# Scaling the softmax rows of a tile on two engines: the key row on VectorE, the four query rows on GpSimd

## The chip, the cores and the metric

The kernel runs on one core of a Trainium2 chip. The metric is device time in microseconds (us), and shorter is better. Five engines of the core matter here, and the profile abbreviates them: PE is TensorE (matmuls and transposes), with PEld for its weight loads; DVE is VectorE; ACT is ScalarE; POOL is GpSimd; SP only issues DMAs. Each engine runs its own instruction list in order, and an instruction waits on semaphores that other engines count up.

## The reference, cut to what matters

One transformer block: attention over 8 sequences of 512 tokens (16 query heads, 4 key/value heads, head size 128), and behind it a mixture of experts. The attention adds two branches, ordinary causal softmax attention on rotated queries and keys, and a gated linear recurrence on softmaxed features:

```python
qs = softmax(q, axis=-1); ks = softmax(k, axis=-1)      # over the 128 features of a head
gl = log_sigmoid(k) / 16
sq, sk = rotary(q), rotary(k)
S = S * exp(g_t)[..., None] + k_t[..., None] * v_t[..., None, :]   # recurrence with qs, ks, gl
o_gla = einsum('bhk,bhkv->bhv', q_t, S)
y = softmax(causal(sq @ sk^T * scale)) @ v
o = 0.5 * y + 0.5 * o_gla ;  out = o @ Wo
```

The change touches only how `qs` and `ks` get their division by the row sum.

## The kernel before, in words

`attention_phase` works through 32 units. A unit is one sequence and one key/value head with its four query heads. Each engine has a function `unit(c, b, g, prepare, more)`, written as a list of steps in a fixed order. `g` counts the key/value heads of sequence `b`. Unit `c` does two things at once: it attends with what the unit before prepared (scores, softmax, transposes, output, projection), and it prepares the features of the next unit. A head unit (`c` is None) only prepares; the last unit prepares nothing, so there are 32 preparations. The first seven sequences are a hardware loop, the eighth is written out behind it.

A preparation has four tiles of 128 tokens, one in each step `s` = 0 to 3 of a unit; `a` numbers them, 128 in all. For a tile:

- PE makes the products for four query heads and one key head (L774, L780), ACT copies them to `qk` (L373).
- DVE takes the maxima (L539) and multiplies by the cosines (L545); POOL multiplies by the sines (L253) and rotates (L265, L266).
- ACT makes the gate's logarithm and five exponentials into `soft`, four query rows and one key row of 128 features each, with their sums in `tot` (L390).
- DVE makes `gate` (L551) and, in `soften`, the reciprocal `inv_tot` (L556) and the scaling of all 640 columns of `soft` (L559), in place, which counts `soft_ready`.
- PE, in `turn_features` of the step after, transposes the rotated key (L790) and the softmaxed key (L791) and sums the gates. It waits there for `rot_ready`, `soft_ready` and `gate_ready` together.
- DVE copies the transposed key to `keys` (L565), POOL takes differences (L276, L279), ACT exponentiates them (L406), DVE and POOL multiply queries and keys by them (L572, L576, L285), POOL makes `k_rest` from the softmaxed key (L293).
- PE transposes the softmaxed queries only in `linear` (L809), behind the products of the next tile, and multiplies the local blocks in `chunk_local` (L823).

Between these stand the attention's steps: `row_max` (L517), the exponential on ACT (L352), `normalise` (L523, L525), `turn_probs` (L721), `diagonal` (L533), `attend` (L732, L735), `out_copy` on ACT (L364) and `out_low` on DVE (L598). The mask matmul L709 ends each score block. In units with `g` = 2 DVE also has the layer norm's `statistics` of the next sequence at the start of step 2 and its `refine` (L482 to L488, eight operations on 128x4) at the start of step 3; both stand right behind a `soften`.

The order of all this is written by hand, so no scheduler reacts to the change.

Of the kernel before, what the change touches and what calls it, by code (L numbers as in the profile page):

```python
# [6 lines left out]
P = 128  # L7
# [5 lines left out]
ALU = mybir.AluOpType  # L13
# [7 lines left out]
G = HEADS // KV  # L21
DH = 128
HALF = DH // 2
SEQ = 512
NT = SEQ // P
# [16 lines left out]
def attention_phase(nc, x, w_q, w_k, w_v, w_o, consts, x2):  # L42

    B = x.shape[0]
    QK = (G + 1) * DH
    with ExitStack() as ctx:
# [3 lines left out]
        def sem(name):  # L50
            return ctx.enter_context(nc.semaphore(name))
# [27 lines left out]
        soft = sb("soft", [P, QK])  # L79
        neg_top = sb("neg_top", [P, G + 1])  # L80
        tot = sb("tot", [P, G + 1])
        inv_tot = sb("inv_tot", [P, G + 1])
# [51 lines left out]
        exps_ready = sem("exps_ready")  # L134
        inv_ready = sem("inv_ready")
        rot_ready = sem("rot_ready")
        soft_ready = sem("soft_ready")
        keys_turned = sem("keys_turned")
        kr_t_ready = sem("kr_t_ready")
        keys_copied = sem("keys_copied")  # L140
# [105 lines left out]
        @block.gpsimd  # L246
        def _(pool):
            pool.wait_ge(loaded, ALL_LOADS)

            def rope_sines(a, i):  # L250
                pool.wait_ge(qk_ready, a + 1)
                pool.wait_ge(rot_ready, a)
                nc.gpsimd.tensor_tensor(parts[:, 1, :].rearrange("p (h d) -> p h d", d=HALF),  # L253
                                        qk[:].rearrange("p (h d) -> p h d", d=HALF),
                                        rope[:, i, 1:2, :].to_broadcast([P, 2 * (G + 1), HALF]), ALU.mult).then_inc(sines_ready, 1)

            def rotate(a):
                pool.wait_ge(cosines_ready, a + 1)
                pool.wait_ge(sines_ready, a + 1)
                pool.wait_ge(keys_turned, a)  # L260
                pool.wait_ge(queries_turned, a)
                xc = parts[:, 0, :].rearrange("p (h s d) -> p h s d", s=2, d=HALF)
                xs = parts[:, 1, :].rearrange("p (h s d) -> p h s d", s=2, d=HALF)
                r = rot[:].rearrange("p (h s d) -> p h s d", s=2, d=HALF)
                nc.gpsimd.tensor_tensor(r[:, :, 0, :], xc[:, :, 0, :], xs[:, :, 1, :], ALU.subtract)  # L265
                nc.gpsimd.tensor_tensor(r[:, :, 1, :], xc[:, :, 1, :], xs[:, :, 0, :], ALU.add).then_inc(rot_ready, 1)  # L266

            def differences(a):

                pool.wait_ge(keys_copied, a + 1)  # L270
                pool.wait_ge(q_dec_ready, a)
                pool.wait_ge(k_dec_ready, a)
                run = keys[:, P:2 * P]
                runs = run.rearrange("p (c s) -> p c s", s=SUB)
                mid = runs[:, :, SUB // 2 - 1:SUB // 2]
                nc.gpsimd.tensor_tensor(decay[:, 0:NSUB * P].rearrange("p (c s) -> p c s", s=P),  # L276
                                        mid.to_broadcast([P, NSUB, P]),
                                        run.unsqueeze(1).to_broadcast([P, NSUB, P]), ALU.subtract)
                nc.gpsimd.tensor_tensor(decay[:, NSUB * P:(NSUB + 1) * P].rearrange("p (c s) -> p c s", s=SUB),  # L279
                                        runs, mid.to_broadcast([P, NSUB, SUB]), ALU.subtract).then_inc(diffs_ready, 1)  # L280

            def decayed_keys(a):
                pool.wait_ge(decay_ready, a + 1)
                pool.wait_ge(local_done, a)
                nc.gpsimd.tensor_tensor(k_dec[:], decay[:, 0:NSUB * P].rearrange("p (c s) -> p c s", s=P),  # L285
                                        keys[:, 0:P].unsqueeze(1).to_broadcast([P, NSUB, P]), ALU.mult).then_inc(k_dec_ready, 1)

            def key_rest(ua, i):
                a, n = NT * ua + i, (NT - 1) * ua + i
                pool.wait_ge(span_ready, a + 1)  # L290
                pool.wait_ge(update_done, n)
                pool.wait_ge(soft_ready, a + 1)
                nc.gpsimd.tensor_tensor(k_rest[:], span[:, P:2 * P], soft[:, G * DH:QK], ALU.mult).then_inc(k_rest_ready, 1)  # L293

            def unit(c, b, g, prepare, more):
                ua, p = (0, 0) if c is None else (c + 1, (g + 1) % 2)
                if prepare and c is not None:
                    pool.wait_ge(attended, G * c)
                for s in range(NT):
                    if prepare and s:  # L300
                        differences(NT * ua + s - 1)
                        key_rest(ua, s - 1)
                        decayed_keys(NT * ua + s - 1)
                    if prepare:
                        if s == 0 and (c is None or more and g == KV - 1):

                            pool.wait_ge(xn_turned, NT if c is None else NT * (b + 2))
                        rope_sines(NT * ua + s, s)
                        rotate(NT * ua + s)
                if prepare:  # L310
                    differences(NT * ua + NT - 1)
                    decayed_keys(NT * ua + NT - 1)
            each_sequence(pool, lambda: None, unit)
# [135 lines left out]
        def _(dve):  # L449
# [101 lines left out]
                nc.vector.scalar_tensor_tensor(out=gate[:], in0=qk[:, G * DH:QK], scalar=0.0, in1=logs[:],  # L551
                                               op0=ALU.min, op1=ALU.subtract).then_inc(gate_ready, 1)

            def soften(a):
                dve.wait_ge(exps_ready, a + 1)
                nc.vector.reciprocal(inv_tot[:], tot[:]).then_inc(inv_ready, 1)  # L556
                dve.wait_ge(inv_ready, a + 1)
                s = soft[:].rearrange("p (h d) -> p h d", d=DH)
                nc.vector.tensor_tensor(s, s, inv_tot[:].unsqueeze(2).to_broadcast([P, G + 1, DH]),  # L559
                                        ALU.mult).then_inc(soft_ready, 1)  # L560

            def decays(a):
                dve.wait_ge(keys_turned, a + 1)
# [50 lines left out]
            def unit(c, b, g, prepare, more):  # L614
# [11 lines left out]
                for s in range(NT):  # L626
# [31 lines left out]
                        normalise(c, s + 1, 2)  # L658
                    if prepare:
                        gate_logs(NT * ua + s)  # L660
                        soften(NT * ua + s)
                    if c is None:
                        split_low(STAGES + s)
                if c is not None:
# [16 lines left out]
        def _(pe):  # L681
# [102 lines left out]

            def turn_features(a):
                pe.wait_ge(rot_ready, a + 1)
                pe.wait_ge(soft_ready, a + 1)
                pe.wait_ge(gate_ready, a + 1)
                pe.wait_ge(local_ready, a)
                nc.tensor.transpose(tr_ps[0][:, 0:P], rot[:, G * DH:QK], ident[:])  # L790
                nc.tensor.transpose(tr_ps[0][:, P:2 * P], soft[:, G * DH:QK], ident[:])  # L791

                nc.tensor.matmul(tr_ps[0][:, 2 * P:3 * P], gate[:], upto[:], start=True, stop=True)
                nc.tensor.matmul(tr_ps[0][:, 3 * P:4 * P], beyond[:], gate[:], start=True, stop=True).then_inc(keys_turned, 1)
# [10 lines left out]
            def linear(a, ua, i, p):  # L805
                pe.wait_ge(keys_copied, a + 1)
                pe.wait_ge(kr_t_ready, a + 1)
                for h in range(G):
                    ins = nc.tensor.transpose(tr_ps[0][:, h * P:(h + 1) * P], soft[:, h * P:(h + 1) * P], ident[:])  # L809
                ins.then_inc(soft_turned, 1)  # L810
# [1047 lines left out]
```

## Time and profile before

| what | value |
|---|---|
| time, median of 3 runs | 3174.81 us (3172.32 to 3178.66) |
| the profiled execution's own time | 3179.41 us |
| its span, first to last instruction | 3177.6 us |
| granted TensorE clock, mean | 0.94 |
| PE / DVE / ACT / POOL busy | 87 / 64 / 47 / 39 % of the span |
| the scaling of `soft` (L559) | 128 times, 106.6 us in all, 833 ns each in the mean |

How to read it: busy shares are means over three stages. The attention fills about the first 2330 us of the span; routing and experts follow and hold nothing of the change. In a timeline row the columns are start, duration, engine, line, operation, output and inputs, count, and in brackets the idle time of the engine just before and what ended it. "issue" there stands for idle time that the profile puts down to no other engine; a wait on several semaphores can hide behind it. The end of a matmul is modelled, so starts say more than ends on PE.

### The profile page before, as it was taken

How to read it: one execution, taken by the hardware profiler on the slowest of the kernel's cores; microseconds unless marked ns; L12 is line 12 of the kernel's file. 1: busy time of each engine (PE TensorE's matmuls, PEld its weight loads, DVE VectorE, ACT ScalarE, POOL GpSimd, SP SyncE). 2: the span in 40 equal slices, each digit the busy share in tenths (PEclk: the TensorE clock that was granted, in tenths of full speed). 3: DMA queues.
4: the chain of work that ended last, by engine and by line, in shares of the span. 5: the costliest groups of instructions: out<-in, count | busy, mean ns of one | idle time of the engine just before them, and what ended most of it. 6: DMA issues, size and time to landing. Idle time of an engine off the chain costs nothing. (4 is left out here: it accounts for less than half of the span.)

```text
span 3177.6 us, 55547 instructions
## 1 busy us (share of the span) xinstructions
PE 2753.4 (87%) x16184; PEld 1741.5 (55%) x16184; DVE 2025.1 (64%) x4855; ACT 1495.6 (47%) x4530; POOL 1244.1 (39%) x1341
## 2 busy tenths in 40 slices
PE   4898999889999989999999999899976888848783
PEld 2565566556555655665565556566644444436552
DVE  5666566666665665676566666666645788746552
ACT  4544455445554444554455545455533222226552
POOL 2333333333333333333333333334411545557773
PEclk8999999999999999999999999999997989979887
DMA  4000000000000000000000000000002312248875
GB/s 152 1 15 1 15 14 1 1 15 14 1 1 15 15 1 15 14 1 1 15 14 1 1 15 14 1 14 1 1 15 101 106 66 93 93 141 254 220 204 139
DMA packets 90481, 143.59 MB, mean 45 GB/s; under 512 B 10918, under 2 KB 45318, under 8 KB 89569
## 3 DMA queue, kind: packets, MB, share of 16 engines
q1 hardware_dynamic: 75792, 119.88, 11.1%
q0 software_dynamic: 14336, 16.19, 3.0%
q10 hardware_dynamic: 80, 4.19, 0.4%
q8 instruction: 133, 2.18, 0.3%
q14 instruction: 140, 1.14, 0.1%
HBM read 109.02 MB, written 44.54 MB: 48 GB/s over the span
## 5 line engine op out<-in xcount | busy, mean ns | idle before, releaser
L352 ACT ACTIVATE prob<-score_ps,neg_max 128x512 f32<-128x512 f32 (+3 forms) x512 | 271.3, 530 | 425.3 <-DVE neg_max L517 372.5
L253 POOL TENSOR_TENSOR parts<-qk,rope 128x640 f32<-128x640 f32 x128 | 197.3, 1542 | 599.7 <-ACT qk L373 572.1
L707 PE MATMUL score_ps<-kr_t,qr_t 128*128 128x512 f32 (+3 forms) x1024 | 372.4, 456 | 30.1 <-issue 21.8
L276 POOL TENSOR_TENSOR decay<-keys 128x512 f32<-128x512 f32 x128 | 134.1, 1048 | 670.7 <-DVE keys L565 670.7
L732 PE MATMUL out_ps<-prob_t,val 128*128 128x512 f32 (+3 forms) x1024 | 303.6, 439 | 14.4 <-ACT prob_t L358 12.0
L517 DVE TENSOR_REDUCE neg_max<-score_ps 128x1 f32<-128x512 f32 (+3 forms) x512 | 244.5, 486 | 58.9 <-PE score_ps L709 54.6
L732 PEld LDWEIGHTS out_ps<-prob_t,val 128*128 128x128 f32 x1024 | 184.6, 190 | 134.7 <-issue 88.4
L525 DVE TENSOR_SCALAR prob<-prob,inv_sum 128x512 f32<-128x512 f32 (+3 forms) x512 | 244.1, 477 | 18.1
L390 ACT ACTIVATE soft<-qk,neg_top 128x128 f32<-128x128 f32 x640 | 247.0, 388 | 8.1 <-DVE neg_top L539 7.8
L572 DVE TENSOR_TENSOR q_dec<-tr_ps,decay 128x512 f32<-128x512 f32 x128 | 88.2, 689 | 234.0 <-ACT decay L406 213.7
L774 PE MATMUL qkv_ps<-wq_high,x_t_high 128*128 128x512 f16 x512 | 206.2, 403 | 25.7 <-DVE wkv_low L459 15.8
L358 ACT COPY prob_t<-prob_ps 128x384 f32<-128x384 f32 (+1 forms) x256 | 94.1, 367 | 243.1 <-DVE prob_t L533 243.1
L707 PEld LDWEIGHTS score_ps<-kr_t,qr_t 128*128 128x128 f32 x1024 | 158.1, 195 | 90.2 <-issue 58.6
L774 PE MATMUL qkv_ps<-wq_low,x_t_high 128*128 128x512 f16 x512 | 205.4, 401 | 0.0
L774 PE MATMUL qkv_ps<-wq_high,x_t_low 128*128 128x512 f16 x512 | 202.9, 396 | 0.0
L523 DVE RECIPROCAL inv_sum<-row_sum 128x1 f32<-128x1 f32 x512 | 81.5, 159 | 174.2 <-ACT prob L352 172.8
L285 POOL TENSOR_TENSOR k_dec<-decay,keys 128x512 f32<-128x512 f32 x128 | 162.9, 1273 | 68.7 <-ACT decay L406 68.7
L823 PE MATMUL tr_ps<-q_dec,k_dec 128*32 128x128 f32 (+3 forms) x1024 | 177.6, 293 | 5.3 <-DVE q_in L576 2.7
L265 POOL TENSOR_TENSOR rot<-parts 128x320 f32<-128x320 f32 x128 | 110.6, 864 | 171.5 <-DVE parts L545 171.5
L823 PEld LDWEIGHTS tr_ps<-q_dec,k_dec 128*32 128x32 f32 (+3 forms) x1024 | 105.6, 149 | 90.6 <-issue 88.3
L1116 POOL DMA_INDIRECT pairs<-r_pair_now,r_sk_i x128 | 125.3, 979 | 45.5 <-issue 45.5
L533 DVE TENSOR_TENSOR prob_t<-prob_ps,local 128x128 f32<-128x128 f32 x256 | 72.9, 285 | 105.2 <-PE prob_ps L721 105.2
(269 smaller groups left out, 7602.6 us busy)
## 6 DMA issues: line engine op xcount, KB each, us to landing
e_wg<-in_L_ffn_W_gate_dram SPq DMA_DIRECT2D x32, 512.0 KB, 5.3
e_wu<-in_L_ffn_W_up_dram SPq DMA_DIRECT2D x32, 512.0 KB, 7.9
e_wd<-in_L_ffn_W_down_dram SPq DMA_DIRECT2D x32, 512.0 KB, 4.7
x_in<-_attn_hidden_states_dram SPq DMA_DIRECT2D x8, 1024.0 KB, 5.1
x<-x_acc SPq DMA_DIRECT2D x8, 1024.0 KB, 5.1
r_xb<-x SPq DMA_DIRECT2D x8, 1024.0 KB, 8.5
r_xr<-x SPq DMA_DIRECT2D x8, 1024.0 KB, 6.3
y<-r_yn SPq DMA_DIRECT2D x8, 1024.0 KB, 10.6
```

The source lines that it names most:

```text
L253: nc.gpsimd.tensor_tensor(parts[:, 1, :].rearrange("p (h d) -> p h d", d=HALF), qk[:].rearrange("p (h d) -> p h d", d=HALF), rope[:, i, 1: ...
L276: nc.gpsimd.tensor_tensor(decay[:, 0:NSUB * P].rearrange("p (c s) -> p c s", s=P), mid.to_broadcast([P, NSUB, P]), run.unsqueeze(1).to_bro ...
L285: nc.gpsimd.tensor_tensor(k_dec[:], decay[:, 0:NSUB * P].rearrange("p (c s) -> p c s", s=P), keys[:, 0:P].unsqueeze(1).to_broadcast([P, NS ...
L352: nc.scalar.activation(prob[:, i % 2, 0:w], score_ps[i % 2][:, 0:w], ACT.Exp, bias=neg_max[:, j:j + 1], accum_out=row_sum[:, j:j + 1]).the ...
L390: ins = nc.scalar.activation(soft[:, h * DH:(h + 1) * DH], qk[:, h * DH:(h + 1) * DH], ACT.Exp, bias=neg_top[:, h:h + 1], accum_out=tot[:, ...
L517: nc.vector.tensor_reduce(neg_max[:, j:j + 1], score_ps[i % 2][:, 0:w], AX_X, ALU.max, negate=True).then_inc(max_ready, 1)
L525: nc.vector.tensor_scalar(prob[:, i % 2, 0:w], prob[:, i % 2, 0:w], inv_sum[:, j:j + 1], None, ALU.mult).then_inc(prob_ready, 1)
L707: nc.tensor.matmul(score_ps[i % 2][:, 0:w], qr_t[p][:, h, i * P:(i + 1) * P], kr_t[p][:, 0:w], start=True, stop=False)
L732: nc.tensor.matmul(out_ps[:, j * P:SEQ], val[p][:, j, :], prob_t[:, j, j * P:SEQ], start=(j == 0), stop=False, skip_group_check=True)
L774: ins = nc.tensor.matmul(qkv_ps[:, 0:G * DH], x_t[x_part][:, d, i * P:(i + 1) * P], wq[w][:, d, gn * G * DH:(gn + 1) * G * DH], start=(d = ...
L823: ins = nc.tensor.matmul(tr_ps[0][0:m, :].rearrange("p (h t) -> p h t", t=P)[:, :, m - SUB:m], k_dec[:, s, 0:m], q_dec[:, :, m - SUB:m], s ...
L1116: pool.indirect_dma_start(pairs_dram, bass.IndirectOffsetOnAxis(ap=sk_i[:, i, k:k + 1], axis=0), pair_now[:, i, k, :], None, bounds_check= ...
```

## The change

`soften` becomes `soften_keys`. DVE still makes the five reciprocals, but then scales only the key row (128 columns), with the reciprocal as a per-partition scalar. A new function `soften_queries` on POOL, behind `rotate` of the same tile, waits for the reciprocals and scales the four query rows (512 columns). Two semaphores take the place of `soft_ready`. PE waits for the key's in `turn_features`, and for the queries' in `linear`. DVE's reciprocal of the next tile waits until POOL has used the last ones.

```diff
-        soft_ready = sem("soft_ready")
+        soft_key_ready = sem("soft_key_ready")
+        soft_query_ready = sem("soft_query_ready")
 ...
+            def soften_queries(a):
+                pool.wait_ge(inv_ready, a + 1)
+                q = soft[:, 0:G * DH].rearrange("p (h d) -> p h d", d=DH)
+                nc.gpsimd.tensor_tensor(q, q, inv_tot[:, 0:G].unsqueeze(2).to_broadcast([P, G, DH]),
+                                        ALU.mult).then_inc(soft_query_ready, 1)
 ...
-                pool.wait_ge(soft_ready, a + 1)                       # key_rest
+                pool.wait_ge(soft_key_ready, a + 1)
 ...
                         rotate(NT * ua + s)
+                        soften_queries(NT * ua + s)
 ...
-            def soften(a):
+            def soften_keys(a):
                 dve.wait_ge(exps_ready, a + 1)
+                dve.wait_ge(soft_query_ready, a)
                 nc.vector.reciprocal(inv_tot[:], tot[:]).then_inc(inv_ready, 1)
                 dve.wait_ge(inv_ready, a + 1)
-                s = soft[:].rearrange("p (h d) -> p h d", d=DH)
-                nc.vector.tensor_tensor(s, s, inv_tot[:].unsqueeze(2).to_broadcast([P, G + 1, DH]),
-                                        ALU.mult).then_inc(soft_ready, 1)
+                nc.vector.tensor_scalar(soft[:, G * DH:QK], soft[:, G * DH:QK], inv_tot[:, G:G + 1], None,
+                                        ALU.mult).then_inc(soft_key_ready, 1)
 ...
             def turn_features(a):
-                pe.wait_ge(soft_ready, a + 1)
+                pe.wait_ge(soft_key_ready, a + 1)
 ...
             def linear(a, ua, i, p):
+                pe.wait_ge(soft_query_ready, a + 1)
```

On DVE, at the end of step 0 of a unit in the loop, there stand before the change (the names in brackets are the semaphores that the instruction waits for):

```order
L551 SCALAR_TENSOR_TENSOR gate<-qk,logs 128x128 [waits keys_turned,logs_step]
L556 RECIPROCAL inv_tot<-tot 128x5 [waits exps_ready]
L559 TENSOR_TENSOR soft<-soft,inv_tot 128x640 [waits inv_ready]
L533 TENSOR_TENSOR prob_t<-prob_ps,local 128x128 [waits local_ready,attended,prob_turned1]
L598 SCALAR_TENSOR_TENSOR o_t_low<-out_ps,o_t_high 128x512 [waits o_high_ready]
```

and now, in the same place (lines behind the new function have moved by 8 or 9):

```order
L559 SCALAR_TENSOR_TENSOR gate<-qk,logs 128x128 [waits keys_turned,logs_step]
L565 RECIPROCAL inv_tot<-tot 128x5 [waits soft_query_ready,exps_ready]
L567 TENSOR_SCALAR soft<-soft,inv_tot 128x128 [waits inv_ready]
L541 TENSOR_TENSOR prob_t<-prob_ps,local 128x128 [waits local_ready,attended,prob_turned1]
L606 SCALAR_TENSOR_TENSOR o_t_low<-out_ps,o_t_high 128x512 [waits o_high_ready]
```

No instruction of DVE has moved; one has shrunk from 640 to 128 columns and changed its kind, and the reciprocal has one more wait.

On POOL, from the sines of a tile to the keys' decay, before:

```order
L253 TENSOR_TENSOR parts<-qk,rope 128x640 [waits rot_ready,qk_ready]
L265 TENSOR_TENSOR rot<-parts 128x5x64 [waits keys_turned,queries_turned,sines_ready,cosines_ready]
L266 TENSOR_TENSOR rot<-parts 128x5x64
L276 TENSOR_TENSOR decay<-keys 128x512 [waits k_dec_ready,q_dec_ready,keys_copied]
L279 TENSOR_TENSOR decay<-keys 128x128
```

and now:

```order
L254 TENSOR_TENSOR parts<-qk,rope 128x640 [waits rot_ready,qk_ready]
L266 TENSOR_TENSOR rot<-parts 128x5x64 [waits keys_turned,queries_turned,sines_ready,cosines_ready]
L267 TENSOR_TENSOR rot<-parts 128x5x64
L272 TENSOR_TENSOR soft<-soft,inv_tot 128x512 [waits inv_ready]
L283 TENSOR_TENSOR decay<-keys 128x512 [waits k_dec_ready,q_dec_ready,keys_copied]
L286 TENSOR_TENSOR decay<-keys 128x128
```

POOL has one more instruction for each tile, 128 in all, between the rotation and the differences of the same tile. PE's list is the same but for the waits.

## Rows read from the trace of the kernel before

**Rows 1.** The page: the granted TensorE clock in 40 slices of the span, in tenths.

```profile
PEclk8999999999999999999999999999997989979887
```

**Rows 2.** Who PE waited for, whole span: total us, times, longest.

```profile
PE tr_ps L790 <- issue: 29.9, 91, 0.6
...
PE tr_ps L790 <- DVE soft L559: 10.0, 5, 3.0
```

**Rows 3.** Who DVE waited for, from 1001.9 to 1015.3 (tile to tile): same columns.

```profile
DVE q_dec L572 <- ACT decay L406: 2.3, 1, 2.3
DVE inv_sum L523 <- ACT prob L352: 1.3, 2, 0.7
```

**Rows 4.** Timeline around one scaling, DVE and PE: start, duration.

```profile
1000.83 0.18 DVE L556 RECIPROCAL inv_tot<-tot 128x5 f32<-128x5 f32 x1
...
1001.04 0.83 DVE L559 TENSOR_TENSOR soft<-soft,inv_tot 128x640 f32<-128x640 f32 x1
...
1001.40 0.22 PE L709 MATMUL score_ps<-ident_b,future_b 128*128 128x128 bf16 x1
...
1001.97 0.30 PE L790 MATMUL tr_ps<-ident,rot 128*128 128x128 f32 x1 [0.34 <-issue]
...
1003.65 0.22 PE L709 MATMUL score_ps<-ident_b,future_b 128*128 128x128 bf16 x1
...
1003.70 0.38 PE L774 MATMUL qkv_ps<-wq_high,x_t_high 128*128 128x512 f16 x1
```

**Rows 5.** Timeline, PE at the third and the first tile of a unit.

```profile
1016.26 0.30 PE L790 MATMUL tr_ps<-ident,rot 128*128 128x128 f32 x1 [0.36 <-issue]
...
1054.20 0.22 PE L709 MATMUL score_ps<-ident_b,future_b 128*128 128x128 bf16 x1
...
1054.67 0.30 PE L790 MATMUL tr_ps<-ident,rot 128*128 128x128 f32 x1 [0.25 <-issue]
```

**Rows 6.** Groups by form, whole span: count, busy us, mean ns, idle before.

```profile
L285 POOL TENSOR_TENSOR k_dec<-decay,keys 128x512 f32<-128x512 f32 x128 | 162.9, 1273 | 68.7 <-ACT decay L406 68.7
...
L276 POOL TENSOR_TENSOR decay<-keys 128x512 f32<-128x512 f32 x128 | 134.1, 1048 | 670.7 <-DVE keys L565 670.7
...
L525 DVE TENSOR_SCALAR prob<-prob,inv_sum 128x128 f32<-128x128 f32 x128 | 36.7, 287 | 4.5
```

**Rows 7.** Timeline: DVE's scaling of 384 columns beside POOL's rotation, and alone.

```profile
999.44 1.04 POOL L266 TENSOR_TENSOR rot<-parts 128x320 f32<-128x320 f32 x1
...
999.87 0.83 DVE L525 TENSOR_SCALAR prob<-prob,inv_sum 128x384 f32<-128x384 f32 x1
...
1041.94 0.42 DVE L525 TENSOR_SCALAR prob<-prob,inv_sum 128x384 f32<-128x384 f32 x1
```

**Rows 8.** Timeline: POOL's start behind the DVE instruction that it waits for.

```profile
1012.02 0.82 DVE L545 TENSOR_TENSOR parts<-qk,rope 128x640 f32<-128x640 f32 x1
...
1012.91 0.86 POOL L265 TENSOR_TENSOR rot<-parts 128x320 f32<-128x320 f32 x1 [1.73 <-DVE parts L545]
```

**Rows 9.** Timeline: POOL's next work, and PE's turn of the queries, behind that tile.

```profile
1006.16 1.05 POOL L276 TENSOR_TENSOR decay<-keys 128x512 f32<-128x512 f32 x1 [5.67 <-DVE keys L565]
...
1007.60 0.60 PE L809 MATMUL tr_ps<-ident,soft 128*128 128x128 f32 x4
```

**Rows 10.** Timeline, a unit with `refine`: DVE's first small operation, PE's next wait.

```profile
1152.10 0.83 DVE L559 TENSOR_TENSOR soft<-soft,inv_tot 128x640 f32<-128x640 f32 x1
...
1152.85 0.16 DVE L482 TENSOR_TENSOR newton<-rstd 128x4 f32<-128x4 f32 x1
...
1155.37 0.52 PE L721 MATMUL out_ps<-ident,prob 128*128 128x128 f32 x3 [1.05 <-DVE o_t_low L598]
```

**Rows 11.** Timeline: DVE's gate (two inputs in SBUF) started while POOL rotates.

```profile
1027.06 0.86 POOL L266 TENSOR_TENSOR rot<-parts 128x320 f32<-128x320 f32 x1
1027.12 0.95 DVE L551 SCALAR_TENSOR_TENSOR gate<-qk,logs 128x128 f32<-128x128 f32 x1
```

**Rows 12.** Timeline: PE's wait in the sequence behind the loop.

```profile
2236.94 0.30 PE L790 MATMUL tr_ps<-ident,rot 128*128 128x128 f32 x1 [0.70 <-DVE soft L559]
```

More of the change, by code:

```diff
@@ L660, in unit @@
                         gate_logs(NT * ua + s)
-                        soften(NT * ua + s)
+                        soften_keys(NT * ua + s)
                     if c is None:
```

## The prediction
> **What bounds the kernel now.** The chain of waits that ends last only reaches back into the experts, so it says nothing about the attention, where the change lies. I read first who PE waited for. Its longest single cause in the attention is L790, the first transpose of `turn_features`, with 29.9 us in 91 waits put down to "issue" and 10.0 us in 5 waits put down to the scaling L559 [rows 2]. The 91 are the same wait: the timeline shows the scaling from 1001.04 to 1001.87 and L790 at 1001.97, 0.10 us behind its end [rows 4]. The reader should see there that PE was ready earlier. The mask matmul in front of L790 starts at 1001.40. Elsewhere the next matmul follows such a mask matmul after 0.05 us (1003.65 to 1003.70), so L790 could have started at 1001.45. PE loses 0.52 us, not the 0.34 that the row shows, since the row counts from a modelled end.
>
> Then I asked who DVE waited for between that scaling and the next. Only ACT: once for `decay` and twice for `prob`, never PE [rows 3]. So inside a unit the pace is set by a loop of DVE, ACT and POOL in which the whole 0.83 us of the scaling lies, and PE, which is nearly full, waits for it once per tile. Two paces stand close together: 14.29 us from L790 to L790 [rows 4, 5] for the first loop, and 14.29 - 0.52 = 13.77 us for PE without its wait.
>
> **The change, part by part.**
>
> *The key row on DVE.* 128 columns times a per-partition scalar, SBUF to SBUF in f32, is what `normalise` does on its narrowest block: 287 ns in the mean of 128 [rows 6]. Against 0.83 us this saves 0.54 us per tile on DVE. Its loop would fall to 14.29 - 0.54 = 13.75 us, a hair under PE's 13.77. So PE becomes the bound, and a tile gains PE's wait, not all of DVE's saving. Check with the same tile: the key is ready at 1001.04 + 0.29 + 0.10 = 1001.43, and PE could go at 1001.45.
>
> PE's wait by tile of a unit: first, 1054.20 to 1054.67 less 0.05 gives 0.42; second, 0.52; third shows 0.36 idle instead of 0.34, so I take 0.52 as well [rows 4, 5]. The fourth has none: the 91 waits and two of the five that name the scaling (the other three are the head's) make 93, three for each of 31 units [rows 2]. A unit gains 1.46 us.
>
> *The query rows on POOL.* One multiplication of 128x512. POOL's two operations of that size take 1.05 and 1.27 us [rows 6]; I take 1.27, the one that multiplies. It starts when the reciprocals are there. POOL's next work, the differences, starts at 1006.16 after 5.67 us of idleness, and PE turns the queries at 1007.60 [rows 9]. The scaling would be done near 1001.4 + 1.3 = 1002.7, over 3 us before the first of them. Hidden; without that cover each tile would cost up to 1.27 us. The extra wait of the next reciprocal is for something done some ten us earlier: nothing.
>
> *What the two engines do to each other.* They cannot always work side by side. `normalise` on 384 columns takes 0.42 us alone and 0.83 us when it starts during POOL's rotation, ending 0.22 us behind it [rows 7]; a small gate operation with two inputs in SBUF takes 0.95 us when it starts during a rotation of 0.86 us [rows 11]. So a DVE operation of these kinds that arrives second is let in some 0.2 us before POOL's recorded end. Both parts of the new scaling start on the same signal, so who is first matters. DVE starts 0.03 us behind its own reciprocal (1001.01 to 1001.04) [rows 4]; POOL starts 0.07 us behind the DVE result that it waits for (1012.84 to 1012.91) [rows 8]. I expect DVE first by 0.04 us, and POOL's part about 0.2 us late, which its 3 us absorb. Behind the scaling DVE runs `diagonal`, `out_low` and `row_max`, each with an input in PSUM; I expect them unhindered, as L572 and its like are now.
>
> The Trainium skill, page "SBUF — State Buffer", section "SBUF: two separate sides", says that the port pair shared by the two is an exclusive lock which whichever starts first holds for its whole instruction. The trace agrees in kind (0.83 against 0.42 us), though DVE got in 0.2 us before POOL's recorded end. By this rule the order of the two starts decides, which is the first rival below.
>
> *The exception, `refine`.* In the seven units with `g` = 2 inside the loop, the scaling of the third tile is followed on DVE by operations with two SBUF inputs, the first at 1152.85, and PE then waits 1.05 us for `out_low` behind them [rows 10]: here DVE is the bound. With the key scaled until 1152.39 and POOL busy until 1153.66, that operation comes in at about 1153.46, 0.61 us later than now. DVE's lead from the two tiles before, 2 x 0.54 = 1.08, falls to 0.47, and this is what the unit gains. If POOL did not hinder it, the unit would gain 1.62; if POOL took 1.05, about 0.7.
>
> *Sum.* A loop sequence has three plain units and one with `refine`: 3 x 1.46 + 0.47 = 4.85, times 7 is 34.0 us. The sequence behind the loop prepares three units, and PE's waits there are longer, 0.70 in place of 0.36 [rows 12], so DVE's saving counts: 9 x 0.54 = 4.9. The head's second to fourth tiles, with the three named waits, gain 0.54 each: 1.6. Together 40.5 us. The profiled execution took 3179.41, so 3138.9 by its own time; the median of the runs is 4.6 lower, so 3134.3. I forecast 3134 us.
>
> Bounds. If everything comes out well (`refine` not hindered, 7 x 1.15 = 8 us more) the gain is 48.5 us. The clock adds to both ends: the granted clock is nine tenths of full or more in the attention's slices [rows 1], so some of it runs below full, and where those stretches fall may shift with every other time. I allow 10 us either way, under half a per cent of the attention's 2330 us.
>
> **The rivals.**
>
> *POOL gets in first (slower).* Place: the two scalings of one tile. Price: DVE's part would end 0.08 + 1.27 - 0.20 + 0.29 = 1.44 us behind the reciprocal instead of 0.86 now, 0.58 us later than before. That goes onto the path in three tiles of each of 31 units, 54 us, and the fourth tile has only some 0.1 us to spare, so up to 15 more: 3229 to 3244 us. It decides as soon as POOL's start beats DVE's by the 0.04 us above. For it: POOL may ask for its inputs before its recorded start. Against it: the recorded order. Chance 9%.
>
> *The wait moves and half the gain is lost.* The two paces of 13.75 and 13.77 us leave nothing to spare. If the key row costs 0.55 us instead of 0.29, by a short collision or a slower form, DVE's loop is the bound again and a tile gains 0.28 us: 84 tiles in the loop and 9 behind it give 26 us less some 5 for `refine`, so about 21: 3154 us. For it: the same kind of instruction takes 0.83 us where POOL is in the way. Against it: POOL is idle when the scaling starts, since the differences follow 5.67 us of idleness. Chance 18%.
>
> *No change.* Another loop, through PE's results, may be as long as the present one, so that the saving turns into waits elsewhere; 3175 us. Against it: DVE waits for PE nowhere between two scalings [rows 3]. Chance 5%.
>
> The rule of the Trainium skill's page "Perfetto Trace Analysis", section "Optimizing Scalar/DVE Operations", is that offloading between VectorE and GpSimd might not help because they share a read port. In this kernel it would show as the first rival's price, and rows 7 and 11 bear it out only where the two overlap.
>
> **How the numbers follow.** Forecast 68%, half gain 18%, no change 5%, slower 9%. The forecast's own range is 3116 to 3146; with the half gain it is 3116 to 3158, which leaves out no change and slower, and about 5% at the low end. This kernel's runs differ by some 0.2%, so less than that cannot be told from no change. Faster by over 0.2%: 68 + 17 = 85%. Within 0.2%: 5%, and 1% from the edge of the half gain, so 6%. Slower: 9%.
>
> **What would show it.** Right: the key's scaling near 0.29 us; L790 about 0.05 us behind the start of the mask matmul in the first three tiles of a unit, and its wait nearly gone from PE's list; distance from L790 to L790 at 13.77 us instead of 14.29; POOL's scaling starting as DVE's ends; `refine` starting some 0.6 us later behind its reciprocal and PE's wait at L721 there grown. Wrong: the key's scaling at 1 us or more (POOL first); L790 still 0.10 us behind the key's end (DVE still the bound); a new wait of PE at L809 for the queries.

## The result, and the profile after

The changed kernel takes 3220.56 us in the median of 7 runs (3205.80 to 3223.77), the kernel before, beside it on the same chip, 3177.43 us in 8 runs (3171.44 to 3184.19). The ratio is 1.0131 with a 95% interval of 1.0112 to 1.0150: 1.3% slower, where 1.3% faster was forecast.

The totals of the engines, from the first part of the page of the kernel after (busy time, share of the span, instructions):

```profile
span 3205.6 us, 55803 instructions
PE 2741.9 (86%) x16184; PEld 1734.9 (54%) x16184; DVE 2063.7 (64%) x4855; ACT 1496.0 (47%) x4530; POOL 1375.4 (43%) x1469
```

DVE's work was to shrink. It grew instead, from 2025.1 to 2063.7 us, with no instruction added. ACT stayed where it was (1495.6 before), and POOL grew by 131.3 us, which is 128 times 1.03. So the page alone says that the time must be looked for in an instruction of DVE that has become longer. The granted clock is not the cause: its mean is 0.948 in the profiled execution after and 0.940 in that before. The groups by line and form (busy us, mean ns, idle time before them and its releaser) show which:

```profile
L567 DVE TENSOR_SCALAR soft<-soft,inv_tot 128x128 f32<-128x128 f32 x128 | 144.1, 1126 | 4.5
L272 POOL TENSOR_TENSOR soft<-soft,inv_tot 128x512 f32<-128x512 f32 x128 | 133.0, 1039 | 64.8 <-DVE inv_tot L565 64.8
```

The key row takes 1126 ns in the mean. The forecast had 287. POOL's scaling, on the other hand, is steady at 1.04 us. The view of each line alone, with its shortest, median and longest, shows the same for single instructions:

```profile
L272 POOL TENSOR_TENSOR soft<-soft,inv_tot x128: 1032/1039/1042, 46.6 to 2347.0; 128x512 f32<-128x512 f32 x128
  DVE inv_tot L565: 64.8, 121
```

```profile
L567 DVE TENSOR_SCALAR soft<-soft,inv_tot x128: 286/1165/1168, 45.6 to 2346.7; 128x128 f32<-128x128 f32 x128
```

DVE's shortest, 286 ns, is the forecast's price, and its median is four times that. POOL was idle and waiting for the reciprocals in 121 of 128 tiles. In those the key row is long. In the seven others, the head's four and the fourth tile of each of the three units behind the loop, POOL comes to the scaling late, and the key row takes 0.29 to 0.67 us.

One tile in time (start, duration, engine, instruction, and in brackets the idle time before it with its releaser). This is the tile of [rows 4], with the mask matmul in front of the transpose:

```profile
1006.67 0.18 DVE L565 RECIPROCAL inv_tot<-tot 128x5 f32<-128x5 f32 x1
1006.88 1.17 DVE L567 TENSOR_SCALAR soft<-soft,inv_tot 128x128 f32<-128x128 f32 x1
1006.92 1.04 POOL L272 TENSOR_TENSOR soft<-soft,inv_tot 128x512 f32<-128x512 f32 x1 [0.60 <-DVE inv_tot L565]
1007.24 0.22 PE L717 MATMUL score_ps<-ident_b,future_b 128*128 128x128 bf16 x1
1007.97 0.28 DVE L541 TENSOR_TENSOR prob_t<-prob_ps,local 128x128 f32<-128x128 f32 x1
1008.15 0.30 PE L798 MATMUL tr_ps<-ident,rot 128*128 128x128 f32 x1 [0.69 <-issue]
```

DVE's recorded start is ahead of POOL's, by exactly the 0.04 us that the prediction worked out (43 to 45 ns in all 121 tiles). Yet POOL runs its 1.04 us as if nothing stood in its way, until 1007.96, and DVE ends some 0.08 us behind it (82 to 84 ns in all 121 tiles; the rows are rounded). The instruction that started second was served first. PE, whose mask matmul started at 1007.24, could have gone on at 1007.29 and goes 0.10 us behind the key's end.

What this does to the pace is read from the first transpose of the following tiles:

```profile
1022.77 0.30 PE L798 MATMUL tr_ps<-ident,rot 128*128 128x128 f32 x1 [0.54 <-issue]
1035.99 0.30 PE L798 MATMUL tr_ps<-ident,rot 128*128 128x128 f32 x1 [0.18 <-issue]
1061.87 0.30 PE L798 MATMUL tr_ps<-ident,rot 128*128 128x128 f32 x1 [0.59 <-issue]
```

From 1008.15 to 1022.77 are 14.62 us, where 14.29 stood before [rows 4, 5]; from 1022.77 to 1061.87 are 39.10, where 38.41 stood. Over the loop's plain units the median distances of the four tiles went from 14.10, 14.43, 12.88 and 25.55 to 14.44, 14.77, 13.22 and 25.88 us: 0.34 more (0.33 in the last), in every one of them. 121 tiles by 0.34 are 41 us, and the medians of the runs differ by 43. In the profiled executions the stretch from the first transpose of the fifth tile to that of the last grew by 37.7 us (2200.8 to 2238.5); their whole times differ by 28.0 (3179.4 to 3207.4), since the parts ahead of it and behind it came out shorter by some ten in this one.

PE's waits say who it waited for (engine, tile and line, releaser: us, times, longest):

```profile
PE tr_ps L798 <- issue: 63.6, 111, 0.9
PE tr_ps L798 <- DVE soft L567: 10.4, 6, 2.7
PE out_ps L729 <- DVE o_t_low L606: 27.2, 17, 2.6
```

The wait that the change was to remove (29.9 us in 91 waits [rows 2]) has doubled. It is again named "issue", and is again the key's scaling.

### The profile page after: what moved, and what is told of

It is laid out like the page before. It is cut to its first block and busy times, and to the rows that moved or that the text cites. A ratio compares the mean times of both kernels' runs of the same rounds, so it can differ in the third digit from the quotient of the medians.

```text
span 3205.6 us, 55803 instructions
## 1 busy us (share of the span) xinstructions
PE 2741.9 (86%) x16184; PEld 1734.9 (54%) x16184; DVE 2063.7 (64%) x4855; ACT 1496.0 (47%) x4530; POOL 1375.4 (43%) x1469
## 5 line engine op out<-in xcount | busy, mean ns | idle before, releaser
L272 POOL TENSOR_TENSOR soft<-soft,inv_tot 128x512 f32<-128x512 f32 x128 | 133.0, 1039 | 64.8 <-DVE inv_tot L565 64.8
L567 DVE TENSOR_SCALAR soft<-soft,inv_tot 128x128 f32<-128x128 f32 x128 | 144.1, 1126 | 4.5
```

Of the source, the lines that this page charges most:

```text
L567: nc.vector.tensor_scalar(soft[:, G * DH:QK], soft[:, G * DH:QK], inv_tot[:, G:G + 1], None, ALU.mult).then_inc(soft_key_ready, 1)
```

## The experiments

All ten compare with the kernel before, whose median beside them was 3177 to 3183 us. The change itself stands first. "Key" is the duration of the key row in its shortest, median and longest instance, in ns.

| kernel | key | POOL's scaling, median | time, us | ratio to before (95%) |
|---|---|---|---|---|
| the change | 286 / 1165 / 1168 | 1039 | 3220.56 | 1.0131 (1.0112 to 1.0150) |
| e1, POOL behind the key | 285 / 286 / 668 | 1042 | 3131.73 | 0.9845 (0.9828 to 0.9861) |
| e2, no scaling of queries | 285 / 286 / 670 | none | 3121.63 | 0.9817 (0.9793 to 0.9842) |
| e3, half the queries on POOL | 286 / 739 / 742 | 613 | 3179.77 | 1.0001 (0.9986 to 1.0016) |
| e4, e1 and POOL behind `refine` | 285 / 286 / 466 | 1040 | 3127.43 | 0.9834 (0.9818 to 0.9850) |
| a1, a short operation first | 285 / 316 / 669 | 1039 | 3124.44 | 0.9817 (0.9801 to 0.9833) |
| a2, key with two inputs | 291 / 292 / 733 | 1145 | 3121.6 (one run) | |
| a3, POOL on another tile | 288 / 739 / 741 | 614 | 3185.8 (one run) | |
| b1, a2 timed | 291 / 292 / 733 | 1145 | 3128.71 | 0.9831 (0.9813 to 0.9850) |
| b2, a2 and POOL behind `refine` | 291 / 292 / 532 | 1146 | 3130.27 | 0.9833 (0.9819 to 0.9846) |
| b3, key by a constant | 226 / 227 / 471 | 1079 | 3131.92 (one run) | |

**e1: POOL waits for the key row.** If the loss is the meeting of the two scalings alone, setting POOL's behind the key's must bring the forecast's gain back.

```diff
             def soften_queries(a):
-                pool.wait_ge(inv_ready, a + 1)
+                pool.wait_ge(soft_key_ready, a + 1)
```

> The query scaling on GpSimd waits for the key's scaling on VectorE to end instead of for the reciprocals. Theory A (the two cannot run side by side, and started together GpSimd is served first): the key row falls from 1.17 to about 0.29 us, GpSimd's part starts some 0.08 us behind it and keeps its 1.04 us; TensorE becomes the bound and the kernel takes 3130 to 3145 us, some 37 us less than before (3177). Theory B (the narrow scaling with a per-partition scalar is itself slow, or slow beside any other work on the tile soft): the key row stays near 1.17 us and the time near 3215. Theory C (VectorE's loop is not what sets the pace): the key row falls to 0.29 us and the time stays within 10 us of before.

Measured: 3131.73 us, ratio 0.9845, 49 us faster than before and some 90 us faster than the change. The key row is 286 ns, and PE's wait at L798 is gone:

```profile
PE tr_ps L798 <- DVE soft L567: 7.3, 3, 2.7
PE tr_ps L798 <- issue: 0.5, 3, 0.2
```

The same tiles in its timeline:

```profile
1030.02 0.28 PE L798 MATMUL tr_ps<-ident,rot 128*128 128x128 f32 x1
1043.53 0.28 PE L798 MATMUL tr_ps<-ident,rot 128*128 128x128 f32 x1
1057.41 0.30 PE L798 MATMUL tr_ps<-ident,rot 128*128 128x128 f32 x1
1070.25 0.27 PE L798 MATMUL tr_ps<-ident,rot 128*128 128x128 f32 x1
```

No row has an idle time in brackets. The distances are 13.51, 13.88 and 12.84 us; in the median of the plain units they are 13.51, 13.84, 12.84 and 25.12, which is 0.59, 0.59, 0.04 and 0.43 less than before. So the prediction's account of the pace holds: with the key row early, PE sets it, and the gain is PE's wait. The whole gain of the change, and its whole loss, hang on one 0.29 us instruction.

**e2: no scaling of the queries.** This leaves POOL's instruction out, and shows what the change could reach if the queries' scaling cost nothing at all.

```diff
-                        soften_queries(NT * ua + s)
...
-                dve.wait_ge(soft_query_ready, a)
...
-                pe.wait_ge(soft_query_ready, a + 1)
+                pe.wait_ge(soft_key_ready, a + 1)
```

> The query rows are not scaled at all (GpSimd's new instruction is left out), the key row is scaled on VectorE as in the change. Theory A: key row 0.29 us, and no collision in refine either: 3122 to 3135 us, some 8 us less than with GpSimd's part behind the key. Theory B (slow form): key row near 1.17 us, time near 3215 us.

Measured: 3121.63 us (3115.44 to 3130.01), ratio 0.9817. The key row is 286 ns. Its tile distances in the plain units (13.50, 13.84, 12.94, 25.13) are e1's to 0.1 us. So in these units POOL's 1.04 us cost nothing where they don't meet the key row: that part of the prediction, "hidden", holds. Over the whole kernel the two are not quite the same: the median is 10 us under e1's, with the ratios' intervals just overlapping, and e1 still has a second meeting, which e4 takes up.

**e3: half of the queries on POOL.** If the key row waits for POOL's whole instruction, it must become shorter with it. Two of four heads stay unscaled.

```diff
-                q = soft[:, 0:G * DH].rearrange("p (h d) -> p h d", d=DH)
+                q = soft[:, 0:2 * DH].rearrange("p (h d) -> p h d", d=DH)
...                 (the factor is cut to the same two heads)
```

> GpSimd scales two of the four query rows (256 columns), the other two are left unscaled; it starts with the reciprocals as in the change. Theory A (the key waits for the whole of GpSimd's instruction): GpSimd's instruction falls from 1.04 to about 0.55 us, the key row from 1.17 to about 0.13 us more than that, 0.68 us; this is 0.15 us less than the old scaling of 0.83 us, so the kernel takes some 10 to 15 us less than before, 3160 to 3170. Theory B: key row near 1.17, time near 3215 us.

The two lines alone:

```profile
L567 DVE TENSOR_SCALAR soft<-soft,inv_tot x128: 286/739/742, 45.0 to 2302.8; 128x128 f32<-128x128 f32 x128
```

```profile
L272 POOL TENSOR_TENSOR soft<-soft,inv_tot x128: 606/613/616, 46.0 to 2303.1; 128x256 f32<-128x256 f32 x128
```

POOL's instruction is 0.43 us shorter, and the key row too (1165 to 739). It isn't slowed by a share, it stands still for nearly the whole of POOL's instruction. The key row is now 0.09 us shorter than the 0.83 of the old scaling, and the tile distances fall by 0.08, 0.09, 0.02 and 0.12 against before. In the profiled execution the stretch of tiles is 7.8 us shorter, but the median of 10 runs shows no gain (3179.77, ratio 1.0001). The direct reading of the key row stands; the small gain in time that follows from it wasn't seen in the total. The granted clock of these ten runs has a median of 0.9375, that of the runs before 0.941; whether the lower clock took the gain, and why it was lower, is open.

**e4: POOL behind the key and behind `refine`.** e1 shows a second meeting, in the units where `refine` follows the key's scaling on DVE (timeline of e1):

```profile
1125.21 0.28 DVE L567 TENSOR_SCALAR soft<-soft,inv_tot 128x128 f32<-128x128 f32 x1
1125.42 0.16 DVE L490 TENSOR_TENSOR newton<-rstd 128x4 f32<-128x4 f32 x1
1125.58 1.04 POOL L272 TENSOR_TENSOR soft<-soft,inv_tot 128x512 f32<-128x512 f32 x1 [0.92 <-DVE soft L567]
1125.61 1.03 DVE L492 TENSOR_TENSOR newton<-newton,vpe 128x4 f32<-128x4 f32 x1
1128.81 0.52 PE L729 MATMUL out_ps<-ident,prob 128*128 128x128 f32 x3 [1.89 <-DVE o_t_low L606]
```

The first operation of `refine` (L490) gets in ahead of POOL, the second (L492, 4 columns) is held for 1.03 us, and PE's wait for `o_t_low` grows from 1.05 [rows 10] to 1.89 us. e4 has e1's edit, and lets POOL wait there for the last of the Newton steps as well:

```diff
+                        if more and g == KV - 2 and s == 2:
+                            pool.wait_ge(newton_step, 8 * (b + 2))
                         soften_queries(NT * ua + s)
```

> As the run with GpSimd's part behind the key, and in the third tile of the seven units with refine GpSimd also waits until refine has ended. Theory A with the collision in refine: the first small operation of refine starts 0.1 us behind the key's end instead of some 0.9 us, and the kernel is 4 to 8 us faster than with the first of these runs alone. If refine does not collide: the same within 2 us.

In its timeline POOL starts behind `refine`, and PE's wait is back at its old size:

```profile
1117.69 0.29 DVE L569 TENSOR_SCALAR soft<-soft,inv_tot 128x128 f32<-128x128 f32 x1
1117.90 0.16 DVE L492 TENSOR_TENSOR newton<-rstd 128x4 f32<-128x4 f32 x1
1119.52 1.04 POOL L272 TENSOR_TENSOR soft<-soft,inv_tot 128x512 f32<-128x512 f32 x1 [2.38 <-DVE rstd L498]
1120.42 0.52 PE L731 MATMUL out_ps<-ident,prob 128*128 128x128 f32 x3 [1.04 <-DVE o_t_low L608]
```

The time is 3127.43 us (3119.84 to 3129.24), 4 us under e1, and the intervals overlap. Removing the second meeting shortens PE's local wait. In the profiled executions the stretch from the fifth tile to the last is shorter too, 2142.6 us instead of 2153.6, but these are single executions; that the time of the kernel falls is not shown.

**a1: a short operation of POOL first.** The question was now why POOL is first when DVE's record starts first. If DVE gets hold of what the two share ("the way" from here on) only some hundredths of a microsecond behind its recorded start, POOL's *first* instruction slips in, but not a second one behind it. So POOL first does something that takes 0.19 us (a 128x1 product into a tile of its own) and then the scaling. Nothing else is changed, no wait is moved.

```diff
+        first = sb("first", [P, 1])
...
                 pool.wait_ge(inv_ready, a + 1)
+                nc.gpsimd.tensor_tensor(first[:], inv_tot[:, 0:1], inv_tot[:, 0:1], ALU.mult)
```

> GpSimd, behind the same wait for the reciprocals, first makes one product of a single column into a tile of its own (128x1), and then the query scaling; VectorE's part is as in the change. Theory A1 (who has started first is served first; in the change GpSimd took hold within the 0.04 us between the two starts): the short operation gives VectorE the time to get in, the key row takes 0.3 to 0.5 us, GpSimd's long part waits for it, and the time is 3130 to 3150 us. Theory A2 (GpSimd has the right of way whenever it wants, also over a VectorE operation that waits already): the key row waits for both, some 1.3 us, and the time is 3225 to 3240 us.

```profile
1028.44 0.32 DVE L569 TENSOR_SCALAR soft<-soft,inv_tot 128x128 f32<-128x128 f32 x1
1028.48 0.19 POOL L272 TENSOR_TENSOR first<-inv_tot 128x1 f32<-128x1 f32 x1 [0.60 <-DVE inv_tot L567]
1028.63 1.04 POOL L274 TENSOR_TENSOR soft<-soft,inv_tot 128x512 f32<-128x512 f32 x1
```

The timeline shows the key row at 0.32 us instead of 1.17, though POOL has *more* to do and its long scaling is recorded as starting 0.13 us before the key row ends. The time is 3124.44 us, ratio 0.9817; the interval overlaps e1's. That is less than the 3130 to 3150 expected, and POOL's long scaling did not wait for the key row either (1039 ns). The key row waits for one instruction of POOL, the one that comes first, and not for POOL as such.

**a2: the key row with two inputs.** The key row as before the change, a product of two tensors with the reciprocal spread over the columns, instead of a per-partition scalar:

```diff
-                nc.vector.tensor_scalar(soft[:, G * DH:QK], soft[:, G * DH:QK], inv_tot[:, G:G + 1], None,
+                nc.vector.tensor_tensor(soft[:, G * DH:QK], soft[:, G * DH:QK], inv_tot[:, G:G + 1].to_broadcast([P, DH]),
                                         ALU.mult).then_inc(soft_key_ready, 1)
```

> The key row is scaled by a tensor-tensor product (both factors read from SBUF as tensors, the reciprocal repeated along the row) instead of one with a per-partition scalar; all else as in the change. Theory A (any VectorE operation that reads two streams from SBUF waits for GpSimd's whole instruction): 1.17 us again, time 3205 to 3225 us. If only the per-partition form is held up: about 0.28 us as gate takes alone, time near 3130 us.

The 1.17 us of theory A did not come. The key row takes 0.29 us, POOL's scaling 1.15 instead of 1.04, and the single run took 3121.6 us. The form of the instruction decides who is first, at the same starts and on the same columns.

**a3: POOL on another tile.** Both scalings write into `soft`. To see whether the shared tile is the cause, POOL multiplies 256 columns of a tile that nobody else touches, and the queries stay unscaled:

```diff
-                q = soft[:, 0:G * DH].rearrange("p (h d) -> p h d", d=DH)
+                q = other[:].rearrange("p (h d) -> p h d", d=DH)
...                 (the factor, too, is a tile of its own, set to 1 once)
```

> GpSimd, at the same place and behind the same wait, multiplies 256 columns of a tile that nobody else touches instead of the query rows, which are left unscaled. To be read against the run with two of four query rows on GpSimd (0.61 us there, the key row 0.74). Theory A (the two engines' way to SBUF is shared, whatever the tile): the same again, key row 0.72 to 0.76 us, time 3165 to 3187. Theory D (they collide because both work on the tile soft): key row 0.29 us, time 3115 to 3135 us.

```profile
1013.18 0.74 DVE L573 TENSOR_SCALAR soft<-soft,inv_tot 128x128 f32<-128x128 f32 x1
1013.23 0.61 POOL L278 TENSOR_TENSOR other<-other,factor 128x256 f32<-128x256 f32 x1 [0.60 <-DVE inv_tot L571]
```

The timeline shows what e3 showed (the key row's median is 739 ns, with 614 on POOL), though the two instructions have no tile in common. It isn't the tile and not its addresses; what is left is something that the two engines share on their way to the memory, which no record shows by itself.

**b1: a2 timed.** The same edit, in five runs.

> The kernel with the key row scaled by a tensor-tensor product once more, timed. Theory E (with two streamed inputs VectorE has hold of the shared way by its recorded start and GpSimd, 0.05 us later, waits 0.1 us; with the per-partition scalar it has not): key row 0.29 us, GpSimd's part 1.15 us, 3115 to 3135 us. If the one look was chance: between 3170 and 3225 us.

```profile
1027.02 0.29 DVE L567 TENSOR_TENSOR soft<-soft,inv_tot 128x128 f32<-128x128 f32 x1
1027.06 1.15 POOL L272 TENSOR_TENSOR soft<-soft,inv_tot 128x512 f32<-128x512 f32 x1 [0.60 <-DVE inv_tot L565]
```

3128.71 us (3121.23 to 3134.94), ratio 0.9831. The two starts are 0.04 us apart, as in the change, and here DVE is first and POOL waits 0.11 us. Without any new wait, by the form of one instruction, the change goes from 1.3% slower to 1.7% faster.

**b2: a2 and POOL behind `refine`.** The edit of a2 and e4's wait for `refine`; POOL otherwise starts with the reciprocals, without e1's edit.

> As the run before it in this list, and in the third tile of the seven units with refine GpSimd's part waits until refine has ended. The collision in refine costs 0.84 us of TensorE's waiting at L729 each time (1.89 against 1.05 us); without it 4 to 7 us less than the run before in this list, 3110 to 3128 us.

PE's wait for `o_t_low` in b1:

```profile
PE out_ps L729 <- DVE o_t_low L606: 33.0, 17, 2.6
```

and in b2:

```profile
PE out_ps L731 <- DVE o_t_low L608: 27.1, 17, 2.6
```

The wait is 5.9 us shorter, back at the 27.2 of the change, but the 4 to 7 us less that were expected of the time did not show: 3130.27 us (3125.17 to 3133.66), not distinguishable from b1. In the profiled executions the stretch from the fifth tile to the last is 5.9 us shorter (2144.3 after 2150.2), while a2 and b1, which are the same program, differ by 3.5 there (2153.7 and 2150.2). Whether the meeting with `refine` costs anything in the end stays open: 6 us would be less than the spread of one kernel's runs.

**b3: the key row by a constant.** Two theories were left of why the per-partition scalar loses: that it is fetched before the instruction takes the way, or that an instruction of one tensor input as such takes it later than one of two. This one has one tensor input and no scalar to fetch: a constant, 1/128, stands in place of the reciprocal, so the key is not scaled by its own sum.

```diff
-                nc.vector.tensor_scalar(soft[:, G * DH:QK], soft[:, G * DH:QK], inv_tot[:, G:G + 1], None,
+                nc.vector.tensor_scalar(soft[:, G * DH:QK], soft[:, G * DH:QK], 0.0078125, None,
```

> As the change, but the key row is multiplied by the constant 1/128 instead of the per-partition reciprocal (the key's scaling by its own sum is left out); VectorE's operation still waits for the reciprocals. Theory E1 (fetching the per-partition scalar is what lets GpSimd in first): the key row takes 0.29 us and the time is near 3125 us. Theory E2 (a one-input operation, which streams its row through both ways at once, takes the shared way later than its recorded start, with or without such a scalar): the key row takes 1.17 us, 3205 to 3225 us.

```profile
1027.77 0.23 DVE L567 TENSOR_SCALAR soft<-soft 128x128 f32<-128x128 f32 x1
1027.82 1.08 POOL L272 TENSOR_TENSOR soft<-soft,inv_tot 128x512 f32<-128x512 f32 x1 [0.59 <-DVE inv_tot L565]
```

DVE is first, and its instruction takes 227 ns instead of the 286 of the undisturbed per-partition form. One tensor input isn't the reason. The per-partition scalar costs 0.06 us; DVE's lead is 0.04 to 0.05. If these 0.06 us lie ahead of the moment at which the way is taken, POOL is first by about 0.02. This fits every kernel here; that the 0.06 us lie at the beginning is inferred from who won, as no record shows the moment itself.

## Why the prediction was wrong, point by point

- **PE's wait as what can be gained: right, and sized a little low.** The prediction read 0.42, 0.52, 0.52 and nothing by tile, 1.46 per unit. Where the key row is early (e1), the distances that end at the first to fourth transpose of a unit are 0.43, 0.59, 0.59 and 0.04 us shorter, 1.63 in a plain unit (65.18 instead of 66.81). Three tiles wait and the fourth doesn't, as read; two of the waits were 0.07 longer than the start of the mask matmul let one see.
- **The loop and its two paces: right.** e1's first transposes come without a wait, 13.84 us apart in the median where 14.43 stood; the prediction had 13.77 for a tile of 14.29. The gain forecast was 40.5 us; e1 shows 49.
- **The key row at 0.29 us: right for the instruction alone** (286 ns in e1 and e2), wrong for the place into which it was put.
- **POOL's part hidden: right.** It took 1.04 us, not the 1.27 that were chosen, and e1 and e2 cannot be told apart in their tiles. It was not 0.2 us late in the change; it was on time, and the key row paid.
- **"I expect DVE first by 0.04 us": this is the step that failed.** The distance of the recorded starts came out exactly as worked out (1006.88 and 1006.92). That the earlier recorded start is served first was taken for granted, and the price of the other case was given 9%. The key row was held in all 121 tiles with that lead, and b1 and b3, with the same starts and the same columns, show that the form of the instruction decided it: with a per-partition scalar DVE takes the way too late, which is inferred from who won. In the two meetings that the prediction had rows for, POOL's record starts first, by 0.43 us [rows 7] and by 0.06 [rows 11]. They say what it costs DVE to come second; none of them shows who is served when DVE's record leads by 0.04. The trace before holds such meetings elsewhere, in the experts, with operations of another form and with DMA-issuing instructions of POOL:

```profile
2990.51 1.30 DVE L1687 SCALAR_TENSOR_TENSOR e_wd_low<-e_wd,e_wd_high 128x1024 f16<-128x1024 f32 x1 [0.47 <-ACT e_wd_high L1653]
2990.56 1.47 POOL L1606 DMA_INDIRECT acc<-e_yo,e_goal  x1 [0.46 <-issue]
3027.86 1.23 DVE L1687 SCALAR_TENSOR_TENSOR e_wd_low<-e_wd,e_wd_high 128x1024 f16<-128x1024 f32 x1 [0.47 <-ACT e_wd_high L1653]
3027.91 2.52 POOL L1606 DMA_INDIRECT acc<-e_yo,e_goal  x1 [0.46 <-issue]
```

  The same two instructions meet twice, with DVE's record ahead by 44 and by 46 ns. The first time DVE takes 0.07 us longer, the second time POOL over 1 us (2.52 against 1.47). A lead of this size did not settle it there either.
- **The first rival: it came true, at a smaller price.** Its place was the measured one. Its condition was not: it asked for POOL's start to beat DVE's, and DVE's recorded start kept its lead. Nor do the runs point to its reason, that POOL asks early: in b1 and b3 POOL's instruction is the same and DVE wins at the same distance. Its price was put together from 0.08 + 1.27 - 0.20 + 0.29 = 1.44 us behind the reciprocal. Measured are 0.08 until POOL starts, 1.04 for its instruction and 0.08 until DVE ends, 1.20, against 0.86 before: 0.34 us per tile instead of 0.58. The term that was off is POOL's duration, 1.04 and not 1.27; with it the prediction's own sum, 0.08 + 1.04 - 0.20 + 0.29, gives 1.21. It also reached the fourth tile in full, and so the sum is 41 us, not 54 to 69. The time of 3220.56 lies below that rival's 3229.
- **`diagonal`, `out_low` and `row_max` unhindered: right.** In the change they come behind POOL's scaling, since the key row does. In e1 they run beside it, and take what they took before (timeline of e1):

```profile
1029.51 0.29 DVE L567 TENSOR_SCALAR soft<-soft,inv_tot 128x128 f32<-128x128 f32 x1
1029.73 0.29 DVE L541 TENSOR_TENSOR prob_t<-prob_ps,local 128x128 f32<-128x128 f32 x1
1029.87 1.04 POOL L272 TENSOR_TENSOR soft<-soft,inv_tot 128x512 f32<-128x512 f32 x1 [0.92 <-DVE soft L567]
1029.93 0.68 DVE L606 SCALAR_TENSOR_TENSOR o_t_low<-out_ps,o_t_high 128x512 f16<-128x512 f32 x1
1030.53 0.41 DVE L525 TENSOR_REDUCE neg_max<-score_ps 128x1 f32<-128x256 f32 x1
```

`out_low` takes 683 ns in the mean of 128 here, and 684 in the kernel before. These are the three with an input in PSUM; the key row and the operations of `refine` have theirs in SBUF.
- **`refine`: the meeting was foreseen rightly for a key row that comes first.** In the change itself it doesn't happen: the key row ends behind POOL, so POOL is done when `refine` begins. In b1, where DVE is first as forecast, the first operation of `refine` (L490) is held, 1.00 us instead of 0.16 in all seven units, and ends 0.31 us later behind the reciprocal than before (1.24 instead of 0.93), where 0.61 had been put with 1.27 for POOL. In e1, where POOL starts later, the first operation slips in and the second is held for 1.03. PE's wait grew by 0.83 and 0.84 us in the two; what of it reaches the end isn't settled.
- **Two slips in the working.** The first slice of [rows 1] is 8 and not nine tenths, and 3134 plus the 10 us allowed is 3144, where the range says 3146. Neither bears on the outcome.

The Trainium skill, page "SBUF — State Buffer", section "SBUF: two separate sides", has the pair of ports that the two engines share as an exclusive lock, held for a whole instruction by whichever starts first. The runs agree with the lock: the key row follows POOL's duration, 1165 ns at 1039 and 739 at 613, and isn't slowed by a share. On "starts first" the record of starts was a bad guide: with the per-partition scalar the later recorded start won, in the 121 tiles in which both waited for the reciprocals.

## What to carry to other kernels

When work is split between VectorE and GpSimd and both halves are released by the same signal, the order in which they get to the memory is part of the design: a lead of 0.04 us in recorded starts is no lead, so make the longer half wait for the short one that is urgent (e1), or give the urgent one a form that wins (b1), which these runs show for one form, one size and a lead of 0.04 us. Price such a split with the urgent half at the other's whole duration first, and look for a row in which the two start within a few hundredths of each other before putting that case at a small chance. A change that came out slower may need one line: here the same split with another wait or another form is 1.5% to 1.8% faster than the kernel before, and which of these versions is best could not be told.

## What the runs showed of the hardware that was not expected

- A per-partition scalar costs an f32 operation of 128 columns 0.06 us (286 against 227 ns with a constant), and in a race with GpSimd it costs the lead.
- A 128x128 product of two tensors takes 0.29 us on VectorE, as long as the form with a scalar, and in b1 gets in ahead of a GpSimd instruction that is recorded 0.04 us later.
- The key row, when held, ends 0.08 us behind GpSimd's recorded end, at 512 columns of GpSimd (the change) as at 256 (e3), less than its own 0.29 us. If it does the whole of its work behind the hold, the hold ends some 0.2 us ahead of GpSimd's recorded end (an estimate, 0.29 - 0.08), the 0.20 of the prediction.
- GpSimd's scaling of 512 columns took 1.04 us, though it multiplies like the operation of that size that takes 1.27 [rows 6]. So multiplying is not what makes the other one long; what does is not shown.
